# Four-layer attention stack: the value products of four tiles in one block every fourth step, and another order of output products in the tail

## The edit

The value products of a group of four tiles were spread over four steps, a quarter (eight products) in each. They are now done in one block of 32 products, in the third of those four steps, after that step's score. This holds in kind 1 and kind 2. In the tail of the last layer the output products are issued for columns 2 and 3 after VectorE's first copy, and for columns 4 and 5 after ScalarE's second copy, where all four waited for both.

```diff
--- before.py
+++ after.py
@@ -229,10 +229,10 @@
             k = (s + 6) // 4 if s % 4 == 2 else 0
         return k if SET_RING[self.kind] <= k < self.sets else None
 
-    def quarter_at(self, s):
-
-        group, quarter = divmod(s - VALUE_AFTER[self.kind], GROUP)
-        return (2 * group + quarter // 2, quarter % 2) if 0 <= 2 * group < HALVES_OF[self.kind] else (None, None)
+    def halves_at(self, s):
+
+        group, step = divmod(s - VALUE_AFTER[self.kind], GROUP)
+        return (2 * group, 2 * group + 1) if step == GROUP // 2 and 0 <= 2 * group < HALVES_OF[self.kind] else ()
 
     def last_steps(self):
         return self.tiles + VALUE[self.kind] + (2 if self.kind == 1 else 1)
@@ -1013,17 +1013,20 @@
                     last_turn(2)
                     pe.wait_ge(wo_in_all, 16 * CH)
                     pe.wait_ge(S["o_dve"], u.at("o_dve", 2 * (PAIRS - 2)))
+                    pe.wait_ge(S["copied_dve"], u.at("copied_dve", 1))
+                    for c in range(2, 4):
+                        own_products(c, range(PAIRS - 2))
                     pe.wait_ge(S["copied"], u.at("copied", 2))
-                    pe.wait_ge(S["copied_dve"], u.at("copied_dve", 1))
-                    for c in range(2, CH):
+                    for c in range(4, CH):
                         own_products(c, range(PAIRS - 2))
                     last_turn(3)
                     pe.wait_ge(S["copied_dve"], u.at("copied_dve", 2))
                     for c in range(2):
                         own_products(c, range(PAIRS - 2))
-                    for half in range(HALVES_OF[2] - 2, HALVES_OF[2]):
-                        for e in range(2):
-                            own_values(half, e)
+                    for s in range(u.tiles - 1, u.tiles + VALUE_AFTER[2]):
+                        for half in u.halves_at(s):
+                            for e in range(2):
+                                own_values(half, e)
                     for e in range(2):
                         last_values(e)
                     pe.wait_ge(S["o_dve"], u.at("o_dve", 2 * (PAIRS - 1)))
@@ -1040,9 +1043,9 @@
                         turn(s - TURN[kind])
                     g = s - VALUE[kind]
                     if kind:
-                        half, part = u.quarter_at(s)
-                        if half is not None and (kind == 1 or s < u.tiles - 1):
-                            (quarter_values if kind == 1 else own_values)(half, part)
+                        for half in u.halves_at(s) if kind == 1 or s < u.tiles - 1 else ():
+                            for part in range(2):
+                                (quarter_values if kind == 1 else own_values)(half, part)
                     elif 0 <= g < u.tiles and g % 2 == 0:
                         values(g)
                     if kind == 2 and s == u.tiles - 2:
```

## The computation

```python
x = x + _L0_conv_ref(_gn(x), L0_conv_w_qkv, L0_conv_w_out)
x = x + _L1_conv_ref(_gn(x), ...)
x = x + _L2_conv_ref(_gn(x), ...)
x = x + _L3_conv_ref(_gn(x), ...)

# in a layer: 12 heads of 64, 1024 tokens
qkv = x.reshape(N, HW, C) @ w_qkv + b_qkv
...
attn = jnp.einsum('bqd,bkd->bqk', q, k) * scale
attn = attn + bias_h[..., :, None] + bias_w[..., None, :]
attn = jax.nn.softmax(attn, axis=-1)
out = jnp.einsum('bqk,bkd->bqd', attn, v)
return out @ w_proj + b_proj
```

## Where the time went without the edit

| | before |
|---|---|
| median of 3 runs | 1478.9 us |
| profiled execution, its own time | 1475.2 us |
| its span, slowest core | 1473.4 us |
| granted TensorE clock, both dies | 0.989 and 0.988 |
| TensorE busy | 1383.8 us (94%) |
| VectorE busy | 950.5 us (65%) |
| ScalarE busy | 729.0 us (49%) |
| GpSimd busy | 577.1 us (39%) |
| value products of kind 1 | 768 + 768 of 128x256, 398 and 391 ns each |
| TensorE idle, waiting for the low part of a query set | 14.5 us (layer 2), 10.8 us (layers 1 and 3) |

### One profiled run, no edit

How to read it: one execution, slowest core, us unless ns; L and a number is a source line. 1 busy time by engine, 2 the same in 40 slices (tenths; PEclk the granted TensorE clock), 3 DMA queues, 4 the chain that set the end, 5 groups by cost and what they waited for, 6 DMA issues and landing times.

```text
span 1473.4 us, 20452 instructions; the slowest of 8 cores (1468.2 to 1473.4 us)
## 1 busy us (share of the span) xinstructions
PE 1383.8 (94%) x7356; PEld 989.2 (67%) x7356; DVE 950.5 (65%) x1458; ACT 729.0 (49%) x1354; POOL 577.1 (39%) x554
## 2 busy tenths in 40 slices
PE   4999899999999999999899998999999799889998
PEld 3877667876576666665567775666665467778776
DVE  5325586643387777768946538788888945765553
ACT  2347787224864544545512546555555612444442
POOL 1237584221154544444512235455445512333321
PEclk9999999999999999999999999999999999989999
DMA  4510001521047667567774116777777772333533
GB/s 133 139 44 2 1 1 43 175 79 44 22 98 173 157 151 170 137 158 170 167 201 139 44 43 147 172 182 169 175 173 180 174 180 73 87 107 80 122 83 79
DMA packets 61907, 172.10 MB, mean 117 GB/s; under 512 B 16624, under 2 KB 17648, under 8 KB 61680
## 3 DMA queue, kind: packets, MB, share of 16 engines
q1 hardware_dynamic: 58656, 163.20, 45.3%
q10 hardware_dynamic: 3152, 7.61, 1.3%
HBM read 52.51 MB, written 7.08 MB: 40 GB/s over the span
## 4 chain that ended last, share of the span: by engine, by line
PE 75%; DVE 12%; ACT 3%; POOL 3%; issue 3%; DMA 1%; SPq 1%; DVEq 0%; ACTq 0%; POOLq 0%
PE scb L981 10%; PE pvb L925 5%; DVE negmax L1591 5%; PE ptb L925 4%; PE scb L606 4%; PE pjb L606 4%; PE scb L607 4%; PE scb L608 4%; PE scb L860 4%; PE pjb L607 3%; PE pjb L608 3%; PE ptb L606 3%; PE scb L864 3%; PE scb L865 3%; DVE turns L1615 3%
## 5 line engine op out<-in xcount | busy, mean ns | idle before, releaser
L1765 POOL TENSOR_SCALAR probs<-probs,rinv 128x1024 f32<-128x1024 f32 (+2 forms) x312 | 300.6, 965 | 460.0 <-DVE rinv L1596 459.7
L1316 ACT ACTIVATE probs<-scb,negmax 128x1024 f32<-128x1024 f32 (+2 forms) x300 | 281.4, 938 | 317.7 <-DVE negmax L1591 315.4
L1591 DVE TENSOR_REDUCE negmax<-scb 128x1 f32<-128x1024 f32 (+2 forms) x300 | 298.3, 995 | 184.4 <-PE scb L865 86.7
L1716 POOL TENSOR_TENSOR wlow<-wraw,whigh 128x768 fp32r<-128x768 f32 x82 | 153.1, 1868 | 398.6 <-ACT whigh L1128 398.4
L1615 DVE STREAM_TRANSPOSE turns<-probs 128x1024 f32<-128x1024 f32 x212 | 260.1, 1227 | 3.1 <-DMA ring<-turns 1.7
L1128 ACT ACTIVATE whigh<-wraw 128x768 fp32r<-128x768 f32 x82 | 68.9, 840 | 95.6 <-PE scb L981 36.8
L860 PE MATMUL scb<-ma,sa 128*128 128x512 f32 (+2 forms) x248 | 103.5, 417 | 13.2 <-POOL sl L1758 10.8
L606 PE MATMUL scb<-xh,whigh 128*128 128x512 f32 x264 | 106.3, 403 | 4.8 <-DVE xl L1430 4.8
L925 PE MATMUL ptb<-ring,vals 128*64 128x256 f32 x768 | 105.3, 398 | 4.4 <-DMA ring<-turns 4.4
L925 PE MATMUL pvb<-ring,vals 128*64 128x256 f32 x768 | 103.5, 391 | 1.4 <-DMA ring<-turns 1.4
L607 PE MATMUL scb<-xl,whigh 128*128 128x512 f32 x264 | 103.8, 393 | 0.0
(11 more groups left out here) (217 smaller groups left out, 2749.5 us busy)
## 6 DMA issues: line engine op xcount, KB each, us to landing
ring<-turns SPq DMA_DIRECT2D x848, 128.0 KB, 2.4
wraw<-wq_in SPq DMA_DIRECT2D x24, 384.0 KB, 4.2
wraw<-wk_in SPq DMA_DIRECT2D x20, 384.0 KB, 3.2
wraw<-wv_in SPq DMA_DIRECT2D x20, 384.0 KB, 3.4
wraw<-wo_in SPq DMA_DIRECT2D x18, 384.0 KB, 3.7
x_mid<-x ACTq DMA_DIRECT2D x12, 512.0 KB, 5.6
probs<-x_mid SPq DMA_DIRECT2D x12, 512.0 KB, 5.1
x<-xT_in SPq DMA_DIRECT2D x6, 512.0 KB, 9.5
```

Of the source, the lines that this page charges most:

```text
L1316: act.activation(prob_of(kind, g, t), score_of(kind, g, t), ACT.Exp, bias=negmax[:, g % COLS:g % COLS + 1], accum_out=rsum[:, g % COLS:g % ...
L1591: dve.tensor_reduce(negmax[:, g % COLS:g % COLS + 1], score_of(kind, g, t), AX.X, ALU.max, negate=True).then_inc(S["max_done"], 1)
L1716: pool.tensor_tensor(wlow[:, slot], wraw[:, slot], whigh[:, slot].bitcast(F32), ALU.subtract) \
L1765: pool.tensor_scalar(prob, prob, rinv[:, g % COLS:g % COLS + 1], 1.0, ALU.mult, ALU.mult) \
```

## Forecast, written ahead of the run

The prediction took TensorE, busy 94% of the span, to bound the kernel where the change acts. Its terms, 1479 - 27 (fewer blocks) - 3 (last layer) + 45 (stalls), gave 1494 us, range 1464 to 1512.

## On the chip

Slower: a run takes 1.6% more time than it did.

| | before | changed |
|---|---|---|
| median of the runs | 1478.3 us | 1500.7 us |
| ratio to before | | 1.0155, 95% interval 1.0136 to 1.0175 |
| span of the profiled execution | 1473.4 us | 1497.0 us |
| granted TensorE clock, by core | 0.988 to 0.990 | 0.966 to 0.970 |
| TensorE busy | 1383.8 us | 1368.0 us |

The change makes the kernel 1.55% slower, 22 us. From the page of the changed kernel: busy time of TensorE, and its granted clock in 40 slices of the span.

The account below looks back on a forecast made before the run.

Parts of the forecast that it names:

- the saving: Layers 1 and 2: 144 fewer blocks of value products at about 0.19 us each, 27 us less.
- the stalls at the end of a layer: Last four groups of each layer, without weight products: stalls of some 2 to 2.5 us each, 13 us more than before.
- The stalls in the full periods: Steps 9, 10, 14, 15 of each 16: stalls of about 3.3 us in layer 1, 4.5 in layer 2, 39 us over five periods.
- The last layer: Last layer: 2 us saved by the block, perhaps 1 us by the tail's new order before the output products.
- The strongest way to the other side: Layers 1 and 2: chains done when the block ends, weight products hide most; some 12 us of stalls remain, 1461 us.

## Looking back

### Why the prediction was right in the sum and wrong in three of its terms

The forecast was 1494 us, 1.0% slower, and the measured time is 1500.7 us, 1.55% slower. The direction, the range and the mechanism of the stalls hold. But the saving was put at half its size, the growth of the stalls at the end of a layer at three times its size, and a term, the clock, was missing. That the sum still came within 7 us is luck: a saving 25 us too small and a missing loss of 22 us or more hide each other.

**The main cause of the loss is the half clock that the stalls brought down on TensorE.** In layer 2 the changed kernel has a mean granted clock of 0.90 from the first value product to the last, before 0.99; the levels are full (2.4 GHz) and half (1.2 GHz). With needless products, whose results are overwritten, put into the stalls of layers 1 and 2 the clock was 0.99 again, and the kernel took 1478.9 us and not 1500.7: it did more work in 22 us less, and was within 0.2% of the kernel before. Where the clock had stayed up, the same products changed nothing. In layer 1 a full period of 16 steps takes 59.3 us with and without them. In layer 2 it takes 54.2 us with them and took 54.25 us without them in the one period that the changed kernel ran wholly at the full clock, but 56.0 to 57.0 us with 6.8 us at half clock and 57.6 to 57.7 us with 10.2 us. At the full clock, then, the saving and the stalls nearly cancel: a full period of layer 1 goes from 59.7 down to 59.3 us, one of layer 2 from 53.1 up to 54.2 us. The lower clock costs 22 us, as much as the whole loss. This step was absent from the forecast, which carried the idle time over at full clock. The Trainium skill, "TensorE: Matmul & The Clock Gate", Part 1, "What's actually happening", says that a clock gate sets the array to 1.2 or 2.4 GHz by how busy it has been recently; the run with needless products agrees.

**The stalls in the full periods: right, in place and size.** The forecast said that a score waits for a chain behind the score two tiles back (maximum, reciprocal, scaling, low part of the queries), that value products were its cover, and that steps 9, 10, 14 and 15 of each 16, which have no weight products (the products of the next heads' keys and values), would stall once those were gone, 3.3 us in layer 1 and 4.5 in layer 2, 39 us in all. The stalls stand ahead of the scores of steps 10, 11, 14 and 15. By the idle time in the profile they are 3.7 us in layer 1 and 4.9 to 5.7 us in layer 2; read from the starts of the products, beyond their usual distance of 0.23 us, they are 1.6, 0.3, 0.7 and 1.7 us in layer 1 and 2.1, 0.2 (in some periods 0.9), 1.2 and 2.1 us in layer 2. Until step 80 of the two layers the idle time grew from 5.1 to 44.4 us, so by 39 us. It is the cover that is missing, not GpSimd's order: with the low part made ahead of the scaling the waits for GpSimd fell from 48.7 to 3.2 us, those for the exponential rose from 20.5 to 70.5, and the time stayed at 1498.6 us. And with two half blocks in four steps, so that any two neighbouring steps hold one, the two waits were 29 us and the kernel took 1453.2 us, 1.6% faster than before.

**The stalls at the end of a layer: too large.** The forecast had the last four groups of each layer, which have no weight products, stall 13 us more than before. They do stall, 1.9 to 3.3 us each and 21.5 us in all, but before it was 17.4 us already, in layer 1 as well as in layer 2: only 4 us more. The forecast took 45 us for both terms where its parts gave 52, and 43.5 us were measured.

**The saving: half its size.** The forecast took 0.19 us for each block of value products that disappears, 27 us for 144. It counted only the longer distances before the first and after the last product and took the block's 1.02 us for eight products as pure work. Blocks of 8, 16 and 32 products take 1.02, 1.87 and 3.60 us, so one product is worth 0.107 us and 0.17 us of each block are a fixed cost. A block costs about 0.36 us, and 144 of them about 52 us. That is an estimate from single blocks and full periods, and rather the most: with half blocks 96 blocks went, 35 us at this price, and the whole kernel became 23 us faster, with 5 us more of waits. A single length of a block cannot show the fixed cost; it takes two lengths.

**The last layer: right.** Forecast were 3 us less; with the last layer's changes alone the kernel took 1474.1 us, 2.5 us less (ratio 0.998). The 2.4 us wait before the output products is gone. What the block and the new order gave singly was not measured.

**The sum again:** about -52 for the changes between kinds of products, +44 for the stalls, -3 for the last layer, and +22 measured in all leave some 33 us for the clock and whatever is not told apart. By the mean granted clock (0.988 of 1473.4 us, 0.966 of 1497.0 us) the slowest core spends 35 us at half clock before and 102 us changed, which is at most 34 us of lost cycles. The run with needless products gave back 22 us. The other 11 us stay open: the saving may be less than 52 us, and some of the lost cycles fall where TensorE would have waited anyway (where the clock fell right behind the score of step 10, the wait of step 11 is nearly gone).

**The strongest way to the other side** was that the block's cost falls away and few stalls remain, with 1461 us. The changed kernel did not go there, but the variant with half blocks did, with 1453.2 us.

### What to carry to other kernels

Before work is gathered into one block, ask what its pieces were covering: each piece that filled the time of a chain on other engines is also cover, so let the block be no larger than leaves cover between a step and the one that depends on it. Of the three sizes run here (8 products in every step, 16 in every second, 32 in every fourth) the middle one was the fastest. To price a change between kinds of products, read blocks of two lengths; the distances at the ends show only part of it. And when a change makes TensorE wait more, look at the granted clock by stage before adding up the idle time.

### What was not expected of the hardware

- The clock's answer to stalls was far from proportional. In layer 1, waits of 1.6, 0.3, 0.7 and 1.7 us in 59.3 us left the clock at full level until step 80; in layer 2, waits of 2.1, 0.2, 1.2 and 2.1 us in about 57 us brought it to half level again and again, some 48 to 61 us in all with the last 16 steps, whose waits are up to 3.3 us. What exactly tips it was not tested. The same page of the Trainium skill has a section "HAM oscillation — how this bites in real kernels", which tells of such swings where the engine waits for DMA; here they came with waits of 2.1 us for other engines.
- Needless products of TensorE made the changed kernel 22 us faster (1500.7 to 1478.9 us).
- With needless products in layer 2 alone, cores 2 and 3, and 6 and 7, ran 137 to 160 us on end at a clock of 0.81, while the two other cores of each die did not.
- One more product in a block of value products costs 0.107 us, and each block 0.17 us beside that, apart from its ends.
